# Stacks of 72 rows without padding, one scale for self attention's two norms, and a self lead of seven slots

### What does this kernel compute?

```python
def _layernorm(x, axis=-1, eps=1e-05):
    m = jnp.mean(x, axis=axis, keepdims=True)
    v = jnp.var(x, axis=axis, keepdims=True)
    return (x - m) / jnp.sqrt(v + eps)
def _rms(x, w):
    return x * jax.lax.rsqrt(jnp.mean(x * x, axis=-1, keepdims=True) + EPS) * w   # EPS = 1.1920929e-07
# inside the block, whose x is the layer norm of the stream so far:
h = _rms(x, n1_w)
q = _rms(heads(wq), qn_w)
k = _rms(heads(wk), kn_w)
v = heads(wv)
scores = jnp.einsum('bhqd,bhkd->bhqk', q, k) * HD ** (-0.5)
...
x = x + ao
```

### What does the change do?

The stacks end at row 72, the maxima and ones follow at rows 72 to 74, and the zero rows and their fills go. GpSimd's remaining fills of ones come first. For self attention, the layer norm and the RMS norm behind it become one scale: RMS * RSTD squared is 1 / (var * (1 + EPS) + LN_EPS * EPS), so VectorE writes the RMS-normed rows straight from X; the layer norm itself (Y) is written later, after the splits. The second query stack of the first cross attention is issued by SyncE after the first item's maxima, its norm on VectorE a slot later. Self attention's lead goes from six to seven slots, and its preparation begins a slot earlier and is one step shorter. In the step to layer 1, the last four expert outputs come before the first four slots instead of between them.

```diff
 TB = S // P
 QUADS = H // 4
 ITEMS = B * QUADS
-STACK = 96
-STACKED = 9 * HD
+STACK = 9 * HD
 TOP = STACK + 3
 NEG = -float(2 ** 100)
 FLT_MAX = 3.4028234663852886e38
...
 SELF_START, CROSS1_START = 7, 1000
-START_QUERIES1, START_KEYS1, START_WEIGHTS = (-6, 0), (-1, 0), (2, 0)
-START_SELF = [(20, 21), (34, 35)]
+START_QUERIES1, START_STACK1, START_KEYS1, START_WEIGHTS = (-5, 0), (-3, 0), (-1, 0), (2, 0)
+START_SELF = [(19, 19), (34, 34)]
 START_FFN0 = (52 + SELF_START, 0)
 START_HIDDEN = (4 * 2 * ITEMS + SELF_START, 0)
 START_HIDDEN1 = (CROSS1_START + 4 * ITEMS, 0)
...
-LEAD = (7, 6, 7)
+LEAD = (7, 7, 7)
 S_ORDER = (0, 3, 2, 1)
 T_SLOT = {}
...
         rs_b = sb("rs_b", [P, 1])
         eps_ln = sb("eps_ln", [P, 1])
         eps_rms = sb("eps_rms", [P, 1])
+        eps_both = sb("eps_both", [P, 1])
         msk = sb("msk", [P, B, TB, SC], BF16)
         msk_t = sb("msk_t", [KT, B, 2 * S], BF16)
         ident_b = sb("ident_b", [P, P], BF16)
...
         tail = sb("tail", [P, S])
         stats = sb("stats", [P, NT, 6])
         mv = sb("mv", [P, NT, 2])
-        sm = sb("sm", [P, 6, NT])
-        RSTD, VAR2, RMS, LOGV, GSUM, GINV = range(6)
+        sm = sb("sm", [P, 7, NT])
+        RSTD, VAR2, RMS, LOGV, GSUM, GINV, LOGV2 = range(7)
         rden = sb("rden", [P, 2, TB, 4])
         nmax = sb("nmax", [P, 2, 16])
         nres = sb("nres", [P, 2, 16])
...
         stacked3 = sems("stacked3", N_SPLITS)
         var_ready = sems("var_ready", 6)
         rstd_ready = sems("rstd_ready", 6)
-        y_normed = sem("y_normed")
         rows_ready = sems("rows_ready", 5)
         rowsT_mm = sems("rowsT_mm", 5)
         rowsT_ready = sems("rowsT_ready", 5)
...
         def stack_dmas(e, k, which):
             if k == SP_K0:
-                dst, src, q_side = lambda at: K0[at:STACKED:9, :, :], lambda i: parts[:, k % 4, i, 0:B * SC], False
+                dst, src, q_side = lambda at: K0[at:STACK:9, :, :], lambda i: parts[:, k % 4, i, 0:B * SC], False
             elif k == SP_K1:
-                dst, src, q_side = lambda at: K1[at:STACKED:9, :, :], lambda i: parts[0:KV * HD, k % 4, i, 0:B * SC], False
+                dst, src, q_side = lambda at: K1[at:STACK:9, :, :], lambda i: parts[0:KV * HD, k % 4, i, 0:B * SC], False
             else:
                 q_side = k < SP_SELF or k >= SP_Q1 or k % 2 == 0
                 b = SP_Q0.index(k) if k < SP_SELF else k - SP_Q1 if k >= SP_Q1 else (k - SP_SELF) // 2
                 stack = QAv if q_side else KSv
-                dst, src = lambda at: stack[at:STACKED:9, b, :, :], lambda i: parts[:, k % 4, i, :]
+                dst, src = lambda at: stack[at:STACK:9, b, :, :], lambda i: parts[:, k % 4, i, :]
             for part in which:
                 e.wait_ge(hi_ready if part == 0 else split_ready, k + 1)
...
             for t in range(TB):
                 if outputs:
                     outputs(1, t)
-                attention_slot(LAST_SLOTS[t])
+            for slot in LAST_SLOTS[:TB]:
+                attention_slot(slot)
         GATE_STAGES, QUERY_STAGES = (5, 8), (4, 7, 9, 10)
...
         TAIL_BANK, GT_BANK = 5, 7
-        FILL_K0, FILL_QA0, FILL_QA1, FILL_V, FILL_K1, FILL_KS0, FILL_KS1, FILL_W_TAIL, FILL_TAIL, FILL_VS, FILL_ALL = range(1, 12)
+        FILL_V, FILL_W_TAIL, FILL_TAIL, FILL_VS, FILL_ALL = range(1, 6)
         @block.sync
...
             sp.dma_start(X[:, tiles(1), :], x_v[1]).then_inc(in_x[1], 16)
             sp.dma_start(bv_b[:, :], bv.partition_broadcast(P)).then_inc(in_bv, 16)
-            sp.wait_ge(pool_fills, FILL_K0)
             stack_dmas(sp, SP_K0, (0, 1))
-            sp.wait_ge(pool_fills, FILL_QA0)
             stack_dmas(sp, SP_Q0[0], (0, 1))
             sp.wait_ge(ones_ready, 1)
...
                                 (KS[STACK:TOP, K0_AT + K0_N:], 8, rest), (K1f[STACK:TOP, :], KV, B * SC)):
                 sp.dma_start(stack.rearrange("p (a w) -> p a w", w=w),
                              ones_b[STACK:TOP, 0:w].unsqueeze(1).to_broadcast([3, n, w])).then_inc(stack_fill, 16)
-            sp.wait_ge(pool_fills, FILL_QA1)
-            stack_dmas(sp, SP_Q0[1], (0, 1))
+
+            def queries1():
+                stack_dmas(sp, SP_Q0[1], (0, 1))
+                yield
             def keys1():
                 yield
-                sp.wait_ge(pool_fills, FILL_K1)
                 for part in range(2):
                     stack_dmas(sp, SP_K1, (part,))
                     yield
...
                 yield
             def prep_self(b):
-                for _ in range(8):
+                for _ in range(7):
                     yield
-                sp.wait_ge(pool_fills, FILL_KS1)
                 stack_dmas(sp, SP_SELF + 2 * b, (0,))
                 yield
                 stack_dmas(sp, SP_SELF + 2 * b, (1,))
...
                 sp.dma_start(QAv[STACK:TOP, b, 4 * g:4 * g + 4, :].rearrange("p h (t c) -> p (h t) c", c=P),
                              nrows[:, N % 2, :]).then_inc(max_rows[N % 2], 16)
-            run_slots(FIRST_SLOTS, attention_slot, [(START_KEYS1, keys1()), (START_WEIGHTS, load_weights()), (START_SELF[0], prep_self(0)),
+            run_slots(FIRST_SLOTS, attention_slot, [(START_STACK1, queries1()), (START_KEYS1, keys1()), (START_WEIGHTS, load_weights()), (START_SELF[0], prep_self(0)),
                                               (START_SELF[1], prep_self(1))])
             run_all(prep_cross1(0))
             for slot in LAST_SLOTS[:TB]:
...
                     fills[0] += 1
                     ins.then_inc(pool_fills, 1)
-            def zero_rows(stack):
-
-                fill(stack.bitcast(F32), 0.0)
-
-            zero_rows(KS[64:STACK, K0_AT:K0_AT + K0_N])
-            zero_rows(QA[64:STACK, 0:H * S])
-            zero_rows(QA[64:STACK, H * S:])
-            pool.wait_ge(pool_fills, fills[0])
+            fill(V0[:, :, :, :, HD], 1.0, last=False)
+            fill(V1[:, :, :, :, HD], 1.0)
             stack_dmas(pool, SP_K0, (2,))
             stack_dmas(pool, SP_Q0[0], (2,))
-            pool.wait_ge(pool_fills, fills[0])
-            fill(V0[:, :, :, :, HD], 1.0, last=False)
-            fill(V1[:, :, :, :, HD], 1.0)
-            pool.wait_ge(pool_fills, fills[0])
-            zero_rows(K1f[64:STACK, :])
-            pool.wait_ge(pool_fills, fills[0])
             stack_dmas(pool, SP_Q0[1], (2,))
             stack_dmas(pool, SP_K1, (2,))
-            zero_rows(KS[64:STACK, 0:K0_AT])
-            zero_rows(KS[64:STACK, K0_AT + K0_N:])
             pool.wait_ge(pool_fills, fills[0])
             fill(w_tail[:, :], 0.0)
             pool.wait_ge(pool_fills, fills[0])
...
                 link(nc.scalar.activation(sm[:, LOGV, ts], src[:, ts], ACT.Ln, bias=eps[:, 0:1]))
                 nc.scalar.activation(sm[:, to, ts], sm[:, LOGV, ts], ACT.Exp, scale=-0.5).then_inc(rstd_ready[stage], 1)
-            def rms_rows(stage, b):
+            def inv_sqrt_both(b):
+
                 ts = tiles(b)
-                act.wait_ge(var_ready[stage], b + 1)
+                act.wait_ge(var_ready[N_SELF], b + 1)
+                link(nc.scalar.activation(sm[:, LOGV, ts], mv[:, ts, 1], ACT.Ln, bias=eps_both[:, 0:1], scale=1.0 + RMS_EPS))
+                nc.scalar.activation(sm[:, RMS, ts], sm[:, LOGV, ts], ACT.Exp, scale=-0.5).then_inc(rstd_ready[R_SELF], 1)
+                link(nc.scalar.activation(sm[:, LOGV2, ts], mv[:, ts, 1], ACT.Ln, bias=eps_ln[:, 0:1]))
+                nc.scalar.activation(sm[:, RSTD, ts], sm[:, LOGV2, ts], ACT.Exp, scale=-0.5).then_inc(rstd_ready[N_SELF], 1)
+
+            def rms_rows(b):
+
+                ts = tiles(b)
+                act.wait_ge(var_ready[R_FFN0], b + 1)
                 link(nc.scalar.activation(sm[:, LOGV, ts], sm[:, VAR2, ts], ACT.Ln, bias=eps_rms[:, 0:1]))
                 link(nc.scalar.activation(sm[:, RMS, ts], sm[:, LOGV, ts], ACT.Exp, scale=-0.5))
                 for t in range(TB * b, TB * b + TB):
                     last = nc.scalar.activation(U[:, t, :], Y[:, t, :], ACT.Identity, scale=sm[:, RMS, t:t + 1])
-                last.then_inc(rows_ready[T_SELF if stage == R_SELF else T_FFN0], 1)
+                last.then_inc(rows_ready[T_FFN0], 1)
             def rows_t(stage, b, scale=None):
...
                     nc.scalar.activation(sq[:, r, :], sq[:, r, :], ACT.Exp, scale=-0.5).then_inc(rms_ready, 1)
                 yield
-                inv_sqrt(N_SELF, b, mv[:, :, 1], RSTD, eps_ln)
-                yield
-                yield
-                act.wait_ge(y_normed, b + 1)
-                rms_rows(R_SELF, b)
+                inv_sqrt_both(b)
+                yield
                 yield
                 rows_t(T_SELF, b, V("n1"))
                 yield
...
                 yield
                 if b:
                     exp_table()
-                rms_rows(R_FFN0, b)
+                rms_rows(b)
                 yield
                 rows_t(T_FFN0, b, V("n2"))
                 yield
...
                 yield
             def prep_self(b):
```

(15 more changed lines are left out.)

### Where does the old version spend its time?

One profiled execution on the slowest core, in us unless ns is written; L12 is line 12 of the kernel. 1 busy time (PEld: TensorE's weight loads), 2 busy tenths in 40 slices (PEclk: granted clock), 3 DMA queues, 4 the chain that ended last, 5 costly groups with the idle time before them and its releaser, 6 DMA issues.

```text
span 424.6 us, 6145 instructions
## 1 busy us (share of the span) xinstructions
PE 350.0 (82%) x2244; PEld 183.3 (43%) x2244; DVE 231.7 (55%) x708; ACT 216.7 (51%) x447; POOL 37.0 (9%) x48
## 2 busy tenths in 40 slices
PE   2767899978716979599988887998878999899796
PEld 0544555543203544245554323473464343423464
DVE  6767555661407679167776203055286566751652
ACT  2232566668601586156646727518504677665531
POOL 8416100000300003000010001000100100000000
PEclk9995899999956799599999988999995589969889
DMA  6433223000630016200000000000400400000000
GB/s 200 122 102 87 65 77 123 5 3 1 124 101 0 1 29 137 64 2 3 3 2 3 2 2 0 0 2 0 111 2 3 112 3 2 3 2 2 0 26 25
DMA packets 15447, 16.44 MB, mean 39 GB/s; under 512 B 3661, under 2 KB 13810, under 8 KB 15418
## 3 DMA queue, kind: packets, MB, share of 16 engines
q1 hardware_dynamic: 13210, 12.60, 10.6%
q0 software_dynamic: 2208, 3.46, 3.7%
HBM read 4.78 MB, written 0.52 MB: 13 GB/s over the span
## 4 chain that ended last, share of the span: by engine, by line
PE 56%; DVE 14%; ACT 10%; DMA 10%; SPq 6%; issue 3%; ACTq 0%
PE PS L984 11%; PE PS L961 10%; PE PS L930 6%; SPq L401 6%; DVE nmax L1278 5%; DMA QA<-nrows 4%; PE PS L994 3%; DMA QA<-parts 3%; PE PS L1110 3%; PE PS L963 2%; ACT PR L692 2%; PE PS L1182 2%; PE PS L1128 2%; DVE Y L1259 2%; PE PS L1106 2%
## 5 line engine op out<-in xcount | busy, mean ns | idle before, releaser
L1278 DVE TENSOR_REDUCE nmax<-PS 128x2 f32<-128x308 f32 (+4 forms) x256 | 113.2, 478 | 79.2 <-PE PS L934 40.9
L692 ACT ACTIVATE PR<-PS 96x512 f32<-96x512 f32 (+4 forms) x256 | 122.3, 513 | 61.9 <-PE PS L965 33.9
L930 PE MATMUL PS<-KS,QA 96*128 96x154 bf16 (+4 forms) x256 | 67.0, 291 | 18.5 <-DMA KS<-parts 10.8
L961 PE MATMUL PS<-QA,KS 99*128 99x512 bf16 (+1 forms) x192 | 65.0, 343 | 15.4 <-DMA QA<-nrows 10.0
L930 PEld LDWEIGHTS PS<-KS,QA 96*128 96x128 bf16 x256 | 26.8, 106 | 54.8 <-DVE nmax L1278 24.0
L984 PE MATMUL PS<-PR,V 96*9 96x512 f32 x256 | 37.7, 665 | 0.6 <-ACT PR L692 0.6
L961 PEld LDWEIGHTS PS<-QA,KS 99*128 99x128 bf16 (+1 forms) x192 | 21.0, 110 | 33.7 <-ACT PR L692 14.5
L682 ACT ACTIVATE O<-PS 128x512 f32<-128x512 f32 x24 | 14.2, 594 | 31.9 <-PE PS L984 31.7
L934 PE MATMUL PS<-causal_b,ident_b 128*128 128x128 bf16 x128 | 30.4, 238 | 0.0
L961 PE MATMUL PS<-QA,K 99*96 99x512 bf16 x64 | 28.8, 473 | 1.5 <-ACT PR L692 1.5
L965 PE MATMUL PS<-causal_tb,ident_b 128*128 128x128 bf16 x128 | 28.5, 224 | 0.0
(11 more groups left out here) (165 smaller groups left out, 490.2 us busy)
## 6 DMA issues: line engine op xcount, KB each, us to landing
QA<-parts SPq DMA_DIRECT2D x36, 128.0 KB
wl<-in_late SPq DMA_DIRECT2D x4, 665.5 KB, 4.0
QA<-parts POOLq DMA_DIRECT2D x18, 128.0 KB, 4.5
KS<-parts SPq DMA_DIRECT2D x12, 128.0 KB
KS<-parts POOLq DMA_DIRECT2D x6, 128.0 KB, 6.8
cst<-in_consts SPq DMA_DIRECT2D x1, 552.0 KB, 5.8
X<-in_x SPq DMA_DIRECT2D x2, 256.0 KB, 4.7
out_x<-X SPq DMA_DIRECT2D x2, 256.0 KB, 2.3
```

Source lines behind the costliest of these rows:

```text
L692: nc.scalar.activation(PRv[0:rows, N % 2, hh, at:at + S - q0], bank(T_BANKS[tj % 2], rows, S - q0, q0), ACT.Exp).then_inc(probs, 1)
L930: last = mm(bank(bk, P, w, w * i), q, keys, start=True, stop=layer == CROSS1)
L961: last = mm(bank(bk, rows, S - q0, q0), keys, QAv[0:TOP, b, h, q0:S], start=True, stop=layer == CROSS1)
L1278: nc.vector.tensor_reduce(nmax[:, N % 2, at:at + len(ts)], PS[:, S_BANKS[sj % 3], 0:w * len(ts)].rearrange("p (t k) -> p t k", k=w), AX.X, ...
```

### How fast was the old version?

| what | value |
|---|---|
| time, median of 2 runs (lowest to highest) | 425.8 us (420.73 to 430.87) |
| profiled execution: its own time, its span | 426.65 us, 424.6 us |
| busy share TensorE (PE), VectorE (DVE), ScalarE (ACT), GpSimd (POOL) | 82%, 55%, 51%, 9% |
| longest waits of TensorE's scores | 10.8 us for the key stack (KS from parts), 5.7 us for a store of maxima |
| granted clock 0 to 25, 25 to 50, 50 to 84, 84 to 110, 110 to 126 us | 1.00, 0.73, 1.00, 1.00, 0.71 |
| TensorE busy in the same stretches | 13.49, 17.92, 34.00, 22.13, 4.92 us |

### What happened to the run time?

The edit cost 4.9% of the run time.

The kernel after takes 443.8 us (median of 11 runs, 442.4 to 444.61), against 426.71 us (10 runs, 419.77 to 430.87) for the kernel before on the same chip: a ratio of 1.0492, 95% interval 1.0449 to 1.0536. The ratio compares only the runs within 1.5% of each kernel's fastest, whose median is 422.99 us before; the medians of all runs alone would give 1.040. The kernel after is slower by about 5%. The profiled execution took 443.22 us, its span is 441.4 us, and TensorE's mean granted clock over it is 0.806, against 0.890 before.

What follows compares the result with a forecast made beforehand. The prediction took the kernel up to the first self attention to be bound by chains, not TensorE. Start 7.0, self attention 1.6 and clock 2.0 us summed to a gain of 10.6 us: 415 us, from 405 to 423.

Steps and rivals of the forecast that it cites:

- The step that failed: Score matmuls on the stacks: contracting 72 rows instead of 96 changes no column count, so no TensorE time.
- The term for the clock: From 25 to 50 and 110 to 126 us: shorter idle stretches cost less time at lower clock; 2 us, an estimate.
- The start: Up to the first scores and maxima: normalise, cast and maxima's store shorten the chain, together 7.0 us.
- The first normalise: At the start, beside GpSimd's zero fills: four tiles take 1.11 us instead of 4.14 without them, giving back 3.0 us.
- A cast: At 39.27 us, 16 columns beside the second fill take 3.35 us, neighbours 0.2; TensorE idled 1.8 us, counted as gain.
- the first maxima's store: On the start's chain, 4.90 us: no longer behind the second query stack's stores, 2.2 us counted as gain.
- Self attention: Its preparation: stacks issued one slot earlier, 2.1 us, less 0.5 us for the lead of seven; net 1.6 us.
- The sum: Whole kernel: start 7.0, self attention 1.6 and clock 2.0 us, together 10.6 us faster.
- The other side: After the first maxima: second queries and keys delay next maxima, TensorE stalls, clock falls; about 430 us; slower by over 2% 0.04.

### Why was the prediction wrong?

**The main cause.** The new stacks contract fewer rows, and with fewer rows TensorE's clock stays at the lower level for longer: its mean is 0.806 after the change and 0.890 before. The 72-row stacks alone, in the order and with the fills of before, took 455.5 us, 6.2% more than before; the kernel after with 96 rows put back took 415.4 us, 3.4% less than before. The kernel after as it is took 443.8 us.

| kernel | transposed scores' rows | ratio to before | layer 1's cross attention | granted clock there |
|---|---|---|---|---|
| before | 99 | 1 | 84.4 us | 0.82 |
| after | 75 | 1.0492 | 100.2 us | 0.63 |
| before, 72-row stacks alone | 75 | 1.0622 | 100.1 us | 0.64 |
| after, padding put back | 99 | 0.9663 | 79.0 us | 0.91 |
| before, zeros up to row 124 | 128 | 0.9727 | 81.1 us | 0.92 |
| before, zeros up to row 92 | 96 | 1.0094 | 87.8 us | 0.77 |
| before, 72 rows for the score matmuls alone | 99 | 0.9988 | 87.9 us | 0.77 |

The last two columns are of one profiled execution each (with zeros up to row 92 it was the slowest of ten). The last row shows how far such a stretch can lie from another while the ratio stays at 1; the steps from 0.82 to 0.63 and to 0.91 are larger than that.

**The step that failed** is "contracting 72 rows instead of 96 changes no column count, so no TensorE time". At a given clock it holds. In three kernels, a transposed score of 512 columns takes 0.64 us with 99 rows (before) and 634 ns with 75 (after) at the lower level, and 0.38 us with 99 rows (before) and 377 to 378 ns with 128 (zeros up to row 124) at the higher:

```profile
39.87 0.64 PE L961 MATMUL PS<-QA,KS 99*96 99x512 bf16 x1
44.18 0.38 PE L961 MATMUL PS<-QA,KS 99*96 99x512 bf16 x1
...
L952 PE MATMUL PS<-QA,KS x12: 631/634/635, 32.6 to 48.0; 75*96 75x512 bf16 x12
...
L961 PE MATMUL PS<-QA,KS x12: 377/378/662, 37.6 to 49.1; 128*96 128x512 bf16 x12
```

But which level is granted changed with the rows. The groups of matmuls in layer 1's cross attention of the kernel after show it (number of matmuls; busy us, mean ns of one; idle us before them):

```profile
L952 PE MATMUL PS<-QA,K 75*96 75x512 bf16 x64 | 36.0, 578 | 0.6 <-ACT PR L686 0.5
L921 PE MATMUL PS<-K,QA 72*128 72x154 bf16 x128 | 26.6, 315 | 2.7 <-DVE nmax L1269 2.6
L975 PE MATMUL PS<-PR,V 96*9 96x512 f32 x128 | 26.2, 905 | 0.0
```

With zeros up to row 124, the same groups of the kernel before:

```profile
L961 PE MATMUL PS<-QA,K 128*96 128x512 bf16 x64 | 25.3, 415 | 2.5 <-ACT PR L692 1.5 <-DMA QA<-nrows 0.8
L930 PE MATMUL PS<-K,QA 125*128 125x154 bf16 x128 | 19.9, 246 | 5.4 <-DMA QA<-parts 2.3 <-DVE nmax L1278 1.7 <-DVE X L1480 1.2
L984 PE MATMUL PS<-PR,V 96*9 96x512 f32 x128 | 16.7, 595 | 0.3 <-ACT PR L692 0.3
```

The third group reads neither stack, its shape is the same in both, and it too goes from 595 to 905 ns: it is the clock, not the shape.

**The term for the clock** failed with it. The prediction looked at the granted clock only as a result of idle time: shorter idle stretches should gain 2 us. Instead TensorE was busy 35 us longer for the same matmuls, and of the 16.8 us by which the profiled span grew, 15.8 lie in layer 1's cross attention, which the forecast did not treat. Of the two stretches that it named, 25 to 50 us has less idle time after the change (busy 22.95 us instead of 17.92) and a lower clock all the same, 0.57 instead of 0.73. The other, 110 to 126 us, rose from 0.71 to 0.81, but 126 to 150 us behind it fell from 0.70 to 0.56. In this start of self attention the rows alone do not decide: with the padding put back, the clock is at 0.50 from 115 to 140 us too.

The Trainium skill ("TensorE: Matmul & The Clock Gate", Part 1) says that the slow clock is the default, set by how busy TensorE has lately been, and that sustained matmul activity releases it. This trace differs: TensorE was busy without a gap from 31 to 62 us at 0.50, and the measurement decides. The same page's section "LDWEIGHTS (loading the stationary operand)" says that the contraction's row count does not matter for the time of a weight load. The traces agree. For the transposed scores (after; before; zeros up to row 124; ns least/median/most) a load takes 203 to 205 ns with 75 rows, all at the lower level, and in stretches with both levels up to 205 ns with 99 rows and up to 204 with 128, down to 123 with either:

```profile
L952 PEld LDWEIGHTS PS<-QA,KS x12: 203/204/205, 32.5 to 47.8; 75*96 75x96 bf16 x12
...
L961 PEld LDWEIGHTS PS<-QA,KS x10: 123/180/205, 37.1 to 49.3; 99*96 99x96 bf16 x10
...
L961 PEld LDWEIGHTS PS<-QA,KS x12: 123/124/204, 37.6 to 49.1; 128*96 128x96 bf16 x12
```

**The start** came out near the forecast. The first normalise was to give 3.0 us once GpSimd's fill beside it was gone: it takes 1.11 us where it took 4.14 (the row that the forecast took for the same four tiles was of four others of that size), and the first queries' transposes start 2.6 us earlier (7.98 instead of 10.60 us). A cast that had taken 3.35 us beside the second fill was to give 1.8 us; it takes 0.25 us. The first scores start only 1.8 us earlier (23.41 instead of 25.21 us), as the query stack's transfer takes 6.59 instead of 5.74 us. The first transposed scores start near 32.6 instead of 37.1 us: 4.5 us, where the normalise and the first maxima's store were to give 5.2. TensorE then ran the slots up to 62 us at half clock, and the fourth item's heads were turned back to rows at 85.7 us instead of 81.9: the gain was gone before self attention was prepared.

**Self attention** was to start 8.6 us earlier: 7.0 us from the start and 1.6 us from its shorter preparation. It starts at 123.8 us after the change, 125.9 before; with the 72-row stacks alone it starts at 135.3 us, and with the padding put back at 118.3. So at equal rows the rest of the change brings it forward by 11.5 us at 72 rows (where the fills go as well) and 7.6 us at 96. How much of that is the start and how much the preparation was not tried.

**The sum.** The forecast gain of 10.6 us (2.5%) is near what the change gives without its rows: 3.4% (2.3% to 4.5%) with the padding put back. That agreement is partly luck. This kernel still has the fills: its first normalise takes 4.46 us, so the 3.0 us forecast for it are missing (the cast is short, 0.17 us, as it now runs before the second fill). And part of its gain lies in layer 1's cross attention (79.0 us instead of 84.4, at a clock of 0.91 instead of 0.82), which the forecast did not have. How it divides among the one scale, the later query stack, the lead and the moved outputs was not tried.

**The other side.** The prediction gave "slower" 4%, for stores of maxima held up in SyncE behind the second queries and keys. With the padding put back the issues do stand there, and TensorE waits 2.2 us for the second store; but it waited 2.6 us for such a store in the same part of the kernel before. In the kernel after there is no such wait. It is not the cause.

What stays open: the runs show that the rows of the stacks move the granted clock, and that 24 rows fewer in the score matmuls alone do not measurably (429.3 us, ratio 0.9988). Why these two differ, and what the chip measures, they don't show. The maxima's rows stand at the end of the stack, so their place moved with the length in every kernel with other transposed scores; a kernel that moves the one without the other was not run. By the ratios the rest of the change is worth 3.4% at 96 rows and about 1.2% at 72 (1.0492 against 1.0622), by the profiled spans 12.0 and 9.9 us; with the intervals given, that these differ is not shown.

### What carries over to other kernels?

Removing zero rows from a contraction can cost time even though a matmul takes as long with fewer rows at the same clock: look at the granted clock in each stretch before and after, and where a busy TensorE sits at the lower level, try more rows, not fewer. Here one number that lengthens the zero rows (96 to 125) made the kernel about 2.7% faster, and the same kernel with its 24 zero rows taken away was 6.2% slower. When a change mixes such a part with shorter chains, time the part alone: its loss hid a gain of 3.4%.

### What did the runs show of the hardware that was not expected?

- TensorE was at 1.2 GHz for 31 us without a gap (31 to 62 us after the change, 31 us busy of 31 at 0.50 to 0.52). Just before, from 22 to 31 us, it had been busy 5.51 us of 9 at 0.81.
- The granted clock over a whole kernel follows the rows of the stacks at an unchanged order of instructions: 0.807 to 0.814 with 75 rows under the transposed scores (three of four runs), 0.864 to 0.905 with 99 (13 runs), 0.913 to 0.929 with 128 (4 runs).
- That mean is not the whole of the time: the three runs just named took 453.3 to 455.6 us, and the fourth took 460.9 us at 0.862. Why is not known.
